# Retention state: the decay moves from VectorE's two-step update to a GpSimd product in place

## The edit

VectorE adds the whole unmasked product in PSUM to the state in one operation. GpSimd then multiplies the state by `state_mask` in place, which both clears the blocks that are not kept and applies the decay. The table of decays by row (`state_gain`) goes. ScalarE's copy to `S_hi` waits for GpSimd's product (`decayed`). On GpSimd the two `S_lo` subtractions, each of which stood right behind the rotation sum of its slot, come after both slots' sums and mask products.

```diff
-            sp.dma_start(m["state_gain"][:], a["state_gain"]).then_inc(ready, 16)
...
                 if ahead:
                     for s in slots:
                         rotated(t + 1, s)
+                        pool.wait_ge(st_sum.sem, st_sum.now(t, s))
+                        state = flat(m["state"][s][:])
+                        nc.gpsimd.tensor_tensor(state, state, flat(m["state_mask"][:]), ALU.mult).then_inc(decayed.sem, 1)
+                    for s in slots:
                         pool.wait_ge(S_hi.sem, S_hi.now(t, s))
                         nc.gpsimd.tensor_tensor(flat(m["S"][s][1][:]), flat(m["state"][s][:]), f32(flat(m["S"][s][0][:])),
                                                 ALU.subtract).then_inc(S_lo.sem, 1)
                     keys_low(t + 1)
...
                 v.wait_ge(st_done.sem, st_done.now(t, s))
                 v.wait_ge(s_lo.sem, s_lo.now(t, s))
-                step(nc.vector.tensor_tensor(m["work"][s][:, 1, :], bk(s, 1)[:], flat(m["state_mask"][:]), ALU.mult))
-                for g in range(HG):
-                    last = nc.vector.scalar_tensor_tensor(m["state"][s][:, g, :], m["state"][s][:, g, :], m["state_gain"][:, g:g + 1],
-                                                          m["work"][s][:, 1, g * 4 * DV:(g + 1) * 4 * DV], ALU.mult, ALU.add)
-                last.then_inc(st_sum.sem, 1)
+                v.wait_ge(S_lo.sem, S_lo.before(t, s))
+                state = flat(m["state"][s][:])
+                nc.vector.tensor_tensor(state, bk(s, 1)[:], state, ALU.add).then_inc(st_sum.sem, 1)
...
                 if ahead:
                     for s in slots:
-                        act.wait_ge(st_sum.sem, st_sum.now(t, s))
+                        act.wait_ge(decayed.sem, decayed.now(t, s))
                         nc.scalar.copy(flat(m["S"][s][0][:]), flat(m["state"][s][:])).then_inc(S_hi.sem, 1)
```

More of the change, by code:

```diff
@@ L1536, in retention @@
     m.add("state_mask", [HG, 4 * DV])
-    m.add("state_gain", [HG])
     m.add("pool_spare", [NS])
@@ L1551, in retention @@
     S_lo = signal("S_lo", NS, True)
+    decayed = signal("decayed")
     square, hsum, hrms, on, oT, oT_hi, oT_lo, proj = (signal(n) for n in (
@@ L1556, in retention @@
     rope_in, ready, zeroed = (sem(f"ret_{n}") for n in ("rope_in", "ready", "zeroed"))
-    v_steps, p_steps = signal("v_steps", 5 * NS), signal("p_steps", 3 * NS)
+    v_steps, p_steps = signal("v_steps", 4 * NS), signal("p_steps", 3 * NS)
     slots = range(NS)
@@ L1632, in _ @@
             keys_low(0)
+            pool.wait_ge(ready, 16)
             layer_norm(1, step)
@@ L1694, in scores_low, with add_to_state @@
                                         f32(m["score"][s][0][:]).rearrange("p g h i -> p (g h i)"), ALU.subtract).then_inc(s_lo.sem, 1)
-            def add_to_state(t, s, step):
+            def add_to_state(t, s):
                 v.wait_ge(st_done.sem, st_done.now(t, s))
                 v.wait_ge(s_lo.sem, s_lo.now(t, s))
-                step(nc.vector.tensor_tensor(m["work"][s][:, 1, :], bk(s, 1)[:], flat(m["state_mask"][:]), ALU.mult))
-                for g in range(HG):
-                    last = nc.vector.scalar_tensor_tensor(m["state"][s][:, g, :], m["state"][s][:, g, :], m["state_gain"][:, g:g + 1],
-                                                          m["work"][s][:, 1, g * 4 * DV:(g + 1) * 4 * DV], ALU.mult, ALU.add)
-                last.then_inc(st_sum.sem, 1)
+                v.wait_ge(S_lo.sem, S_lo.before(t, s))
+                state = flat(m["state"][s][:])
+                nc.vector.tensor_tensor(state, bk(s, 1)[:], state, ALU.add).then_inc(st_sum.sem, 1)
             def add_to_h(t, s):
@@ L1722, in body @@
                 for s in slots:
-                    add_to_state(t, s, step)
+                    add_to_state(t, s)
                 if norms:
@@ L1769, in _ @@
             step.end()
-            v.wait_ge(ready, 32)
             v.wait_ge(zeroed, 3 * NS)
```

## The program it belongs to

```python
def body(S, inp):
    qb, kb, vb = inp
    attn = jnp.einsum('bhid,bhjd->bhij', qb, kb) * Dmask
    o_intra = jnp.einsum('bhij,bhje->bhie', attn, vb)
    o_cross = jnp.einsum('bhid,bhde->bhie', qb * cross_decay[None, :, :, None], S)
    S = chunk_decay[None, :, None, None] * S + jnp.einsum('bhid,bhie->bhde', kb * k_decay[None, :, :, None], vb)
    return (S, o_intra + o_cross)
```

## The kernel as it stood

| what | value |
|---|---|
| time, median of 3 runs | 876.36 us (874.79 to 876.51) |
| the profiled execution, its own time / its span | 874.48 us / 872.8 us |
| PE, DVE, ACT, POOL busy | 88%, 72%, 38%, 30% |
| mean granted TensorE clock | 0.892 |
| `state_mask` product on DVE, 128x512 out of PSUM | mean 685 ns |
| state update on DVE, 128x256, two per slot | mean 482 ns |
| `S_hi` copy on ACT, 128x512 | median 618 ns |
| `S_lo` subtraction on POOL, 128x512 | 1294 to 1725 ns |

### Its profile

One profiled execution on the slowest core, in us unless ns is written; L12 is line 12 of the kernel. 1 busy time (PEld: TensorE's weight loads), 2 busy tenths in 40 slices (PEclk: granted clock), 3 DMA queues, 4 the chain that ended last, 5 costly groups with the idle time before them and its releaser, 6 DMA issues. The chain is left out here.

```text
span 872.8 us, 14342 instructions
## 1 busy us (share of the span) xinstructions
PE 766.7 (88%) x4812; PEld 684.9 (78%) x4812; DVE 627.7 (72%) x1607; ACT 328.1 (38%) x762; POOL 265.7 (30%) x383
## 2 busy tenths in 40 slices
PE   5777786999999999995799999998886999999997
PEld 1566675999999999984678887887785888888886
DVE  2665655687778778766799788977743798888765
ACT  2443422323333433322254335434413444443442
POOL 0266632232232232124456455645511000000000
PEclk9567656999999999996799889988957999999998
DMA  8111100000000000004011011001003010000001
GB/s 276 55 54 54 54 12 1 14 12 0 12 12 0 12 12 12 0 1 102 10 32 30 2 32 32 24 9 33 0 1 81 26 25 9 1 2 25 1 25 48
DMA packets 29856, 24.99 MB, mean 29 GB/s; under 512 B 18432, under 2 KB 26752, under 8 KB 29568
## 3 DMA queue, kind: packets, MB, share of 16 engines
q1 hardware_dynamic: 28352, 23.87, 9.3%
q10 hardware_dynamic: 1472, 0.71, 0.4%
HBM read 22.48 MB, written 2.10 MB: 28 GB/s over the span
## 5 line engine op out<-in xcount | busy, mean ns | idle before, releaser
L920 POOL TENSOR_TENSOR experts_hid<-experts_prod,experts_share 128x384 f32<-128x384 f32 x64 | 53.7, 840 | 181.2 <-DVE experts_prod L997 181.2
L1108 ACT ACTIVATE experts_th<-bank 128x384 f32<-128x384 f32 x64 | 31.5, 492 | 75.5 <-PE bank L103 75.2
L103 PE MATMUL bank<-w_down_hi,experts_h_hi 128*128 128x256 f32 x192 | 55.5, 289 | 1.7 <-DVE experts_tmp L948 1.2
L1361 DVE SCALAR_TENSOR_TENSOR mlp_silu<-mlp_th,bank 128x512 f32<-128x512 f32 (+1 forms) x48 | 32.9, 686 | 32.3 <-ACT mlp_th L1432 31.8
L103 PE MATMUL bank<-w_down_lo,experts_h_hi 128*128 128x256 f32 x192 | 54.1, 282 | 0.0
L103 PE MATMUL bank<-w_down_hi,experts_h_lo 128*128 128x256 f32 x192 | 54.1, 282 | 0.0
L1439 ACT CAST mlp_h_hi<-mlp_prod 128x512 fp32r<-128x512 f32 (+1 forms) x48 | 29.9, 623 | 63.0 <-DVE mlp_prod L1364 61.7
L995 DVE SCALAR_TENSOR_TENSOR experts_silu<-experts_th,bank 128x384 f32<-128x384 f32 x64 | 35.3, 551 | 22.5 <-ACT experts_th L1108 20.8
L103 PE MATMUL bank<-w_gate_hi,experts_f_hi 128*128 128x384 f32 (+1 forms) x128 | 49.1, 383 | 2.1 <-DVE experts_f_lo L973 1.3
L1432 ACT ACTIVATE mlp_th<-bank 128x512 f32<-128x512 f32 (+1 forms) x48 | 28.7, 597 | 51.2 <-PE bank L103 50.3
L1119 ACT CAST experts_h_hi<-bank 128x384 fp32r<-128x384 f32 x64 | 30.2, 490 | 43.1 <-PE bank L1177 43.1
(11 more groups left out here) (295 smaller groups left out, 2733.4 us busy)
## 6 DMA issues: line engine op xcount, KB each, us to landing
ret_rope<-in_rope SPq DMA_DIRECT2D x8, 512.0 KB, 3.6
setup_wmod<-in_wmod SPq DMA_DIRECT2D x2, 1536.0 KB, 9.3
x<-in_x SPq DMA_DIRECT2D x1, 2048.0 KB, 19.8
out<-x SPq DMA_DIRECT2D x8, 256.0 KB, 2.3
mix_raw_w_gate<-in_w_gate SPq DMA_DIRECT2D x4, 384.0 KB, 3.1
mix_raw_w_up<-in_w_up SPq DMA_DIRECT2D x4, 384.0 KB, 3.7
mix_raw_w_down<-in_w_down SPq DMA_DIRECT2D x4, 384.0 KB, 3.7
experts_cut_raw<-in_w_qkvg SPq DMA_DIRECT2D x8, 192.0 KB, 2.4
```

The lines of the kernel that those rows point to most:

```text
L103: done = nc.tensor.matmul(out, lhs[x], rhs[y], start=(first and i == 0 and k == 0), stop=(last and i == n - 1 and k == 2), skip_group_chec ...
L920: nc.gpsimd.tensor_tensor(m["hid"][s][:].rearrange("p (e f) -> p e f", f=FE), m["prod"][s][:].rearrange("p (e f) -> p e f", f=FE), m["shar ...
L1108: nc.scalar.activation(m["th"][s][:], gate_of(s, gr), ACT.Tanh, scale=0.5).then_inc(th.sem, 1)
L1361: nc.vector.scalar_tensor_tensor(m["silu"][k % 2][0:r, :], m["th"][k % 2][0:r, :], 1.0, GATE(k)[0:r, :], ALU.add, ALU.mult).then_inc(silu. ...
```

## Timing with the edit

New time over old: 1.0467, so slower.

| what | before | after |
|---|---|---|
| time, median | 876.38 us (6 runs) | 914.60 us (6 runs, 912.88 to 919.28) |
| ratio, 95% interval | 1 | 1.0467 (1.0417 to 1.0518) |
| span of the profiled execution | 872.8 us | 912.5 us |
| mean granted clock | 0.892 | 0.885 |
| PE, DVE, ACT, POOL busy, us | 766.7, 627.7, 328.1, 265.7 | 770.0, 615.2, 326.0, 281.6 |

The account below looks back on a forecast made before the run. The prediction took a chain through GpSimd, VectorE and program-ordered ScalarE to set the middle of a retention turn. Seven turns of 6.3 us make 44 us, less some 2, giving 918 us, 80% between 906 and 930.

Parts of the forecast that it names:

- ScalarE is held at the second state copy, and the oT copy comes late: Retention stage: second state copy waits for slot 1's mask product behind its rotation sum; oT copy ends at 538.8.
- The size, 6.3 us a turn: Delay of projection, turned keys, scores and next turn: product ending near 535.3, then 0.57, 2.3 and 0.59 us on ScalarE.
- Seven turns of it: Seven of the eight retention turns carry a state, so 7 x 6.3 = 44 us.
- the 2 us that were taken off: Deduction of some 2 us from the 44 us, for the last state-carrying turn and shadows elsewhere.
- Nothing comes back from VectorE's shorter update: VectorE sheds about 1 us per slot, but before its 3.11 us wait for the square, so no gain.
- the wait of 3.11 us: VectorE's wait for ScalarE's square in the turn of before, said to absorb the saving of about 1 us per slot.
- TensorE as a fixed background: A retention turn was taken at about 30.9 us, with no term for TensorE's granted clock.
- the forecast of 42 us over before: Whole kernel: 7 x 6.3 = 44 us, less some 2 us, giving 918 us.
- The other side: ScalarE's later work fits under TensorE's; shorter VectorE path wins up to 1 us a turn, about 870 us; faster 3%.
- GpSimd's later S_lo and k_lo stay ahead of their readers: GpSimd makes S_lo and k_lo later after the change, but still before they are read; no cost was added.

## Looking back

### Why the prediction was right, and what it missed

The main cause of the measured outcome is that ScalarE, which works in program order, was made to wait for a GpSimd product that stands late in GpSimd's own order. Before, it copied the states at the first opportunity and went on; after, its second state copy waits for the product of slot 1, behind the rotation sum of slot 1, and holds up tanh, values, keys and the rounding of oT that VectorE and TensorE need. Two runs show it from both sides. With the products moved into a gap of GpSimd, ahead of the rotation sums, and all else of the change kept, the kernel took 871.5 us, against 914.6 with them in their place and 875.9 before. With the kernel of before and only a wait of ScalarE for that rotation sum added, and no work, it took 921.0 us.

The Trainium skill says this order outright (PSUM — Partial Sum Buffer, "Engine vs sequencer instructions"): the queues of ScalarE, VectorE and GpSimd are strict first-in first-out. The trace agrees: ScalarE's tanh, values and keys start back to back from 556.15 us, without a wait of their own, only after the copy that waited until 554.82 us.

Point by point:

- *ScalarE is held at the second state copy, and the oT copy comes late.* Right. The forecast from the turn of before was 6.3 us a turn; the distance from VectorE's second head sum to its subtraction of oT grew from 6.38 to 12.26 us, so 5.88 us.
- *The size, 6.3 us a turn.* Slightly too large, in two terms. The mask product of slot 1 was put at 1.3 to 1.7 us, taken near 1.5, and took 1.26. The work that ScalarE has between its copy and the oT copy was put at 2.3 us and took 2.0 (from the end of the copy at 555.44 to 557.40 us). The product of slot 0 took 1.73 us, and the difference between the two goes with what VectorE does meanwhile. As slot 0's product begins VectorE multiplies two tiles in SBUF, and that operation took 1.29 us against 0.69 for slot 0's, beside which GpSimd has only a root of 8 columns; at slot 1's product VectorE idles. The Trainium skill has the reason (SBUF — State Buffer, "Who interferes with whom"): a VectorE instruction with two SBUF inputs contends with a GpSimd instruction that reads SBUF, and the ports that the two share are an exclusive lock. The two long durations agree with that: the VectorE one began during the GpSimd rotation sum, the product of slot 0 during the VectorE one. The root of 8 columns, which lasts 1.65 us, did not hold the 0.69 us operation that began inside it, so the lock was not felt there.
- *Seven turns of it.* Right: 7 waits, 39.8 us in all, and 40.4 us by that distance. The last carried 5.09 us, so it accounts for 0.8 of the 2 us that were taken off for it and for overlaps elsewhere.
- *Nothing comes back from VectorE's shorter update, as it waits for ScalarE's square afterwards.* Right, though the wait of 3.11 us that was given for it is that of a turn with TensorE at its lower clock. In a turn at full clock the stretch from the subtraction of the rounded scores to the second head sum took 10.40 us before and 10.36 to 10.38 after: VectorE did not wait there before, and waits 0.56 and 1.43 us for the two squares after. With VectorE's shorter update alone, the mask and the decay of the state left out, this stretch summed to 101.3 us over the stage, against 101.0 before. The time of that kernel (862.6 to 879.2 us) could not settle it, as the kernel before spreads over 13 us itself. The two head sums of such a turn, before and then after:

```profile
549.93 0.65 DVE L1728 TENSOR_REDUCE ret_hsum<-ret_work 128x8 f32<-128x512 f32 x1
553.54 0.69 DVE L1728 TENSOR_REDUCE ret_hsum<-ret_work 128x8 f32<-128x512 f32 x1
```

```profile
540.98 0.69 DVE L1730 TENSOR_REDUCE ret_hsum<-ret_work 128x8 f32<-128x512 f32 x1 [0.56 <-ACT ret_work L1826]
545.77 0.69 DVE L1730 TENSOR_REDUCE ret_hsum<-ret_work 128x8 f32<-128x512 f32 x1 [1.43 <-ACT ret_work L1826]
```

- *TensorE as a fixed background.* This was missed. The prediction has no term for the granted clock, and takes a turn at 30.9 us, where the turns of before took 27.6 to 30.7. Two stretches moved with the clock. After the 5.8 us wait the projections ran at a mean clock of 0.61 instead of 1.00, and the stretch behind the wait, up to the next scores, grew by 7.9 us in sum; VectorE's waits for the projections there, which before had none, came to 7.1 us. The outward and inward products took 13.5 us in four turns before and in two after, 10.4 to 11.1 us in the others (15.0 in the last of both), and that shrank the sum by 6.4 us. They nearly cancel, and the loop also began 1.8 us earlier, so the forecast of 42 us over before stands against 38 us measured. That closeness is in part luck: with ScalarE's wait alone the hold was 1 us a turn smaller than in the changed kernel, and the time 6 us longer.
- *The other side, ScalarE's later work hidden under TensorE's and a time near 870 us.* It did not happen: TensorE itself waited 5.83 us for VectorE behind it.
- *GpSimd's later S_lo and k_lo stay ahead of their readers.* Right; no wait for either stands in the trace after. The prediction did not price the roots for turn t+2 that GpSimd makes behind them. In the changed kernel they cost next to nothing (0.7 us in all), since VectorE is late itself. Where ScalarE isn't held they do cost: with the products added and nobody waiting for them, VectorE waited up to 1.87 us a turn for those roots, and the kernel took 881.1 us against 875.9.

On the clock the Trainium skill says (TensorE: Matmul & The Clock Gate, "What's actually happening") that the engine falls to 1.2 GHz when it has been idle and returns to 2.4 GHz after being busy. The rows behind the long wait agree: after 5.83 us idle TensorE's granted clock was 0.50 (1.2 GHz) over the first 3 us of its work, 0.72 over the next 3, then 1.00. The drop inside the outward products of before is otherwise: it came while the engine was busy, as the last section shows, and there the measurement decides.

### What to carry to other kernels

Moving work to an idle engine is priced by where its result stands in that engine's order and by who waits for it in program order, not by the work: here about 3 us a turn on an engine 30% busy cost 38 us behind the rotation sums (914.6 us) and nothing that could be measured in a gap a few instructions earlier (871.5 us against 875.9). Before adding a wait to an engine with slack, list what follows that instruction in its stream and when it is needed. And put the product where its input is ready and the engine idles, ahead of anything that waits for a later stage.

### What the runs showed of the hardware that was not expected

TensorE's clock also fell while it was busy. Before, in one turn (columns: the stretch, its length, busy us and instructions of PE, PEld, DVE, ACT and POOL, the granted clock, DMA share, GB/s):

```profile
513.80:516.00 2.20, 2.17 (x20) 2.20 (x20) 2.17 (x4) 0.47 (x2) 0.00 (x0) 1.00 0.00 0
516.00:519.00 3.00, 3.00 (x15) 2.87 (x15) 2.88 (x9) 0.60 (x1) 0.00 (x0) 0.55 0.00 0
519.00:522.00 3.00, 3.00 (x11) 2.55 (x10) 2.58 (x10) 0.00 (x0) 2.49 (x6) 0.50 0.00 0
522.00:525.00 3.00, 3.00 (x25) 3.00 (x23) 0.76 (x2) 0.00 (x0) 1.06 (x1) 0.81 0.00 0
```

It was busy in all 9 us from 516 on, and the clock was at the lower level for most of them. That costs 3.1 us in such a turn (13.54 against 10.40 us for the same work). The kernel before spread from 865.85 us at a mean clock of 0.902 to 879.07 at 0.886; that the number of such turns makes this spread is likely, but a single trace of it is kept, with four of them. In the changed kernel, in the one with the products moved ahead of the rotation sums and in the one with the products added for nobody, TensorE waits longer elsewhere in a turn, and there the stretch of outward and inward products was shorter in sum by 6.4 to 9.9 us; with ScalarE's wait alone it was shorter by 1.7 us. More waiting ahead of the dense stretch went in most of them with a faster dense stretch; why was not tested.

What VectorE and GpSimd cost each other in SBUF was also plain to see: a VectorE product of two SBUF tiles of 512 columns took 0.69 us with GpSimd idle (slot 1 of the last turn, at 689.81 us after) and 1.29 us beside a rotation sum of GpSimd, a GpSimd product of 512 columns 1.26 us with VectorE idle and 1.73 us begun during the VectorE one.
